# A transformer layer on one core: the second batch's routing woven four items to a task's step instead of two

## The chip, the cores and the metric

The kernel runs on one core of a Trainium2 chip. The metric is the time of one execution on the device, in microseconds (us); smaller is better. TensorE (PE in the rows) does the matrix products and transposes, VectorE (DVE), ScalarE (ACT) and GpSimd (POOL) work on what they leave, and SyncE (SP), ScalarE and GpSimd issue DMAs, which 16 DMA engines carry out.

## The reference

A layer on `x` of shape (2, 1024, 256), all in float32: attention with 16 heads of 128, then a mixture of experts.

```python
x = x + attention(layernorm(x), W_K, W_Q, W_V, W_O)       # causal, softmax, 16 heads
x = x + ffn(layernorm(x), ...)

# ffn: for each of the 2 * 1024 tokens
scores = sigmoid(x @ router.T)                 # 32 experts in 8 groups of 4
sc = scores + bias
group_scores = top2_of_each_group(sc).sum(-1)  # keep the 4 best groups
topk_idx = top_k(masked(sc), 8)                # 8 experts for a token
w = scores[topk_idx] / sum(scores[topk_idx]) * 2.5
out = sum_e c_e * (silu(x @ gate_e.T) * (x @ up_e.T)) @ down_e.T
shared = (silu(x @ sg.T) * (x @ su.T)) @ sd.T
return out + shared
```

## The kernel before

Attention runs first, in 16 head pairs (8 for each batch), and takes about the first 1024 us. Batch 0 is routed inside batch 1's attention. What follows is the mixture of experts: 112 **tasks** in this order: 8 tasks of batch 0's shared expert (128 tokens each), 48 of batch 0's routed rows, 48 of batch 1's routed rows, 8 of batch 1's shared expert. A routed task takes two tiles of 128 rows; a tile belongs to one expert. The 96 tiles of a batch lie in DRAM (`xs`), sorted by expert.

A task has four parts. **A** is gate and up (TensorE into `ps_s`, ScalarE's SiLU into `sg`, VectorE's product into `h`). **B** transposes `h` (TensorE into `ps_t`, ScalarE's copy `hT_hi`, VectorE's remainder `hT_lo`, L1459). **C** is down; shared tasks add it to `acc` (VectorE, L1467), routed ones copy it to `yq` (ScalarE, L1122), which is stored to `xs`. **E** transposes a routed task's rows from `xq` (ScalarE's `a_hi`, L1127; VectorE's `a_lo`, L1470). The function `step_items(n)` weaves them into a **step**: A of task n+2, E of task n+4, B of task n+1, C of task n. All four compute engines walk the same list, so an item inserted in it stands at its place on each engine. B of a task waits on TensorE for `hT_lo` of the task before.

Batch 1 is routed beside the first tasks. Its work is a list of 42 **items** in `after_attention`: N (norm), Y (transpose of the normed tokens), L and M (logits and scores), G0 to G9 (groups and top 8), K0 to K18 with Q, J and Z (ranks, slots of each token's rows, weights `ck`, the table of tile owners, and `need`). One goes ahead of the first step; the others are inserted into the steps. Item K6 writes `slots` (L1399), from which everything indirect is addressed, and K18 writes the owners (L1433).

GpSimd then issues 64 **scatters** of batch 1's normed tokens to `xs` (L632), and 128 **gathers** of the results, batch 0 and then batch 1 (L703), each of 128 rows of 256 floats. They are paced by the tasks: scatter i waits until task `SCATTER_FROM + i // 2` is done, gather i for task `GATHER_FROM + i // 2`. Gathers start when all scatters have landed (L711). They come in groups of eight, and each group first waits until the row quads that `need` names are stored. Batch 1's rows are first loaded in step 48. The gathered rows are added to `acc` by VectorE (F items, L1480): batch 0 two to a step from step 62 on, batch 1 eight to a step from step 104.

Expert weights stream through a ring of eight slots (L493, 0.79 MB a load, from SyncE's queue). A slot is loaded again when the expert in it is done, and SyncE tells TensorE that a load has landed (L482 for batch 0, L489 for batch 1). Row loads (L1081) and row stores (L1096) are issued by ScalarE.

Of the kernel before, what the change touches and what calls it, by code (L numbers as in the profile page):

```python
# [16 lines left out]
G, TOPG, TOPK = 8, 4, 8  # L17
# [5 lines left out]
NT = S // P  # L23
# [52 lines left out]
def items(order):  # L76

    return [(w[0], *(int(i) for i in w[1:].split(".")), *([0] * ("." not in w))) for w in order.split()]
# [22 lines left out]
TAIL = 36  # L101
COMBINE = NT + PT + 6
YQ, XQ, GATHERS = 4, 4, 62
SCATTER_FROM, GATHER_FROM = 15, 15 + NT * TOPK // 2


def task(g):
# [11 lines left out]
def step_items(n):  # L119


    result = [("A", n + 2, 0)] * (n + 2 < NTASK) + [("E", n + 4, 0)] * is_rows(n + 4)
    return result + [("B", n + 1, 0)] * (n + 1 < NTASK) + [("C", n, 0)]


def after_attention():


    extra = items("N3.0 Y2.1 N3.1 N3.2 N3.3 Y3.0 Y3.1 L1.0 L1.1 M1")
    extra += [("G", 1, n) for n in range(10)] + [("K", 1, 0), ("Q", 1, 0)]  # L130
    extra += [("K", 1, n) for n in range(1, 7)] + [("J", 1, 0), ("Z", 1, 0)]
    extra += [("K", 1, n) for n in range(7, 19)]
    result = [extra.pop(0), ("B", 0, 0)]
    for n in range(TAIL):
        step = step_items(n)
        for at in (1, 3) if n < 12 else (2,):
            if extra:
                step.insert(at, extra.pop(0))
        result += step
    assert not extra  # L140
    return result
# [23 lines left out]

START, PAIR, MIDDLE = items(START), items(PAIR), items(MIDDLE)
ROUTE, LAST = items(ROUTE), items(LAST) + after_attention()
SLOTS = woven(PAIR, [("G", 0, n) for n in range(10)] + [("K", 0, 0), ("Q", 0, 0)])
DISPATCH = woven(PAIR, [("K", 0, n) for n in range(1, 7)] + [("J", 0, 0), ("Z", 0, 0)]
# [1424 lines left out]
```

## Time and profile before

| | |
|---|---|
| median of 3 runs | 1421.4 us (1419.0 to 1421.77) |
| the profiled execution | 1423.6 us, span of its instructions 1421.8 us |
| TensorE busy | 1310.0 us, 92% of the span |
| VectorE busy | 964.5 us, 68% |
| ScalarE busy | 725.3 us, 51% |
| GpSimd busy | 609.0 us, 43% |
| mean DMA rate | 154 GB/s over the span |

The page gives busy times of the engines over the whole span, the span in 40 slices of 35.5 us, and the chain of work that ended last; the trace behind it gives the same for any stretch, and single instructions in order of time. Times in the rows are microseconds from the first instruction. "Idle" in brackets is the time in which the engine waited just before an instruction, and what ended the wait.

### The profile page before, as it was taken

Reading aid. Unit: us, or ns where it says so; the run is one execution under the profiler, and the core shown is the slowest. Engines: PE = TensorE matmul, PEld = TensorE weight load, DVE = VectorE, ACT = ScalarE, POOL = GpSimd, SP = SyncE. Lnnn points to the kernel's source line nnn. Section 1 sums busy time; section 2 is a strip of 40 time slices with the busy share of each in tenths; the row PEclk is TensorE's granted clock in tenths of the full one; section 3 lists DMA queues with packets and bytes.
Section 4 is the critical chain, followed back from the end, with each engine's and each line's share of the span. In section 5 each row is a group of like instructions: output and inputs, shape, how many; then the busy total and the mean of one; then the engine's idle time right before and its main releaser. Section 6 shows DMA issues by size and latency. Waiting matters only on the chain.

```text
span 1421.8 us, 29255 instructions
## 1 busy us (share of the span) xinstructions
PE 1310.0 (92%) x8754; PEld 1155.0 (81%) x8754; DVE 964.5 (68%) x2024; ACT 725.3 (51%) x1664; POOL 609.0 (43%) x571
## 2 busy tenths in 40 slices
PE   5999999999999798999899999999889897889993
PEld 4888888888888686878678888888768797888993
DVE  6667666666667868687876666666776752356757
ACT  2555555555555454454545555555445563555550
POOL 4644516445162452213134536441002664455576
PEclk9999999999999899999999999999999998999997
DMA  3344453444534350000001102020437998999972
GB/s 124 116 156 164 138 181 114 159 168 138 173 114 137 115 197 27 20 16 20 12 31 60 56 33 77 26 92 0 152 130 262 403 380 301 314 395 399 399 260 91
DMA packets 120184, 218.55 MB, mean 154 GB/s; under 512 B 9504, under 2 KB 91424, under 8 KB 120096
## 3 DMA queue, kind: packets, MB, share of 16 engines
q1 hardware_dynamic: 56688, 132.58, 26.6%
q10 hardware_dynamic: 51120, 51.26, 10.4%
q0 software_dynamic: 12288, 33.57, 6.6%
q8 instruction: 52, 0.85, 0.2%
q14 instruction: 36, 0.29, 0.1%
HBM read 121.42 MB, written 95.94 MB: 153 GB/s over the span
## 4 chain that ended last, share of the span: by engine, by line
PE 71%; DVE 11%; DMA 6%; issue 5%; ACT 3%; POOL 2%; ACTq 1%; SPq 1%; DVEq 0%; POOLq 0%
PE ps_s L734 7%; PE ps_t L794 7%; PE ps_s L735 7%; PE ps_s L736 7%; PE ps_x L734 6%; PE ps_x L736 5%; PE ps_x L735 5%; PE ps_z L734 5%; PE ps_z L736 5%; PE ps_z L735 5%; DMA ring<-ws 4%; PE ps_t L734 3%; PE ps_t L735 2%; PE ps_t L736 2%; PE ps_s L928 2%
## 5 line engine op out<-in xcount | busy, mean ns | idle before, releaser
L1054 ACT ACTIVATE prob<-ps_s,neg_max 128x128 f32<-128x128 f32 (+7 forms) x256 | 189.6, 742 | 299.7 <-DVE neg_max L1242 299.4
L1257 DVE TENSOR_TENSOR pT_lo<-ps_t,pT_hi 128x512 fp32r<-128x512 f32 (+2 forms) x320 | 191.6, 602 | 67.4 <-ACT pT_hi L1070 65.0
L1242 DVE TENSOR_REDUCE neg_max<-ps_s 128x1 f32<-128x128 f32 (+7 forms) x256 | 188.9, 750 | 10.3 <-PE ps_s L785 9.6
L794 PE MATMUL ps_t<-ident,prob 128*128 128x128 f32 x1152 | 180.4, 274 | 15.5 <-DVE pT_lo L1257 9.4
L1070 ACT ACTIVATE pT_hi<-ps_t 128x512 fp32r<-128x512 f32 (+2 forms) x320 | 165.2, 534 | 52.6 <-PE ps_t L794 50.1
L632 POOL DMA_INDIRECT xs<-xn,slots x128 | 126.5, 988 | 147.3 <-PE ps_z L736 102.1
L794 PEld LDWEIGHTS ps_t<-ident,prob 128*128 128x128 f32 x1152 | 140.4, 141 | 49.4 <-DVE pT_lo L1257 15.5
L559 POOL TENSOR_TENSOR a_hi<-raw_a,zero 128x512 fp32r<-128x512 f32 x32 | 33.4, 1043 | 283.8 <-PE ps_x L736 257.9
L734 PE MATMUL ps_s<-k_hi,q_hi 128*128 128x512 f32 (+2 forms) x384 | 148.4, 386 | 0.8 <-DVE k_lo L1237 0.4
L734 PE MATMUL ps_s<-ring,a_hi 128*128 x384 | 113.5, 296 | 24.4 <-SPq L482 9.8
L736 PE MATMUL ps_s<-k_hi,q_lo 128*128 128x512 f32 (+2 forms) x384 | 133.5, 348 | 0.0
L735 PE MATMUL ps_s<-k_lo,q_hi 128*128 128x512 f32 (+2 forms) x384 | 133.2, 347 | 0.0
L734 PE MATMUL ps_z<-pT_hi,v_hi 128*128 128x512 f32 (+2 forms) x320 | 131.4, 410 | 1.0 <-DVE pT_lo L1257 1.0
L1454 DVE TENSOR_TENSOR h<-sg,ps_s 128x256 f32<-128x256 f32 x112 | 46.9, 419 | 109.1 <-ACT sg L1104 109.1
L736 PE MATMUL ps_z<-pT_hi,v_lo 128*128 128x512 f32 (+2 forms) x320 | 115.8, 362 | 0.0
L735 PE MATMUL ps_z<-pT_lo,v_hi 128*128 128x512 f32 (+2 forms) x320 | 115.3, 360 | 0.0
L735 PE MATMUL ps_s<-ring,a_hi 128*128 x384 | 110.4, 288 | 0.0
L736 PE MATMUL ps_s<-ring,a_lo 128*128 x384 | 109.7, 286 | 0.0
L1272 DVE SCALAR_TENSOR_TENSOR acc<-ps_t,inv_sum,acc 128x256 f32<-128x256 f32 x256 | 107.1, 474 | 0.2 <-PE ps_t L736 0.2
L1104 ACT ACTIVATE sg<-ps_s 128x256 f32<-128x256 f32 x112 | 43.1, 385 | 119.8 <-PE ps_s L736 118.8
L734 PEld LDWEIGHTS ps_s<-ring,a_hi 128*128 128x128 f32 x384 | 74.3, 194 | 31.7 <-issue 31.3
L1232 DVE SCALAR_TENSOR_TENSOR q_lo<-ps_x,q_hi 128x512 fp32r<-128x512 f32 x64 | 44.2, 690 | 53.7 <-ACT q_hi L1045 53.6
(278 smaller groups left out, 3883.4 us busy)
## 6 DMA issues: line engine op xcount, KB each, us to landing
ring<-ws SPq DMA_DIRECT2D x60, 768.0 KB, 6.9
ws<-split_to SPq DMA_DIRECT2D x34, 768.0 KB, 4.1
xs<-taken SPq DMA_DIRECT2D x16, 1536.0 KB, 10.1
xq<-xs ACTq DMA_DIRECT2D x48, 512.0 KB, 11.8
xs<-yq ACTq DMA_DIRECT2D x48, 512.0 KB, 8.5
raw<-experts_dram SPq DMA_DIRECT2D x34, 384.0 KB, 4.6
raw_a<-w_a_dram SPq DMA_DIRECT2D x15, 512.0 KB, 10.4
raw_o<-w_o_dram SPq DMA_DIRECT2D x31, 128.0 KB, 4.0
```

The costliest lines, as they stand in the source:

```text
L632: pool.indirect_dma_start(xs[b], bass.IndirectOffsetOnAxis(ap=slots[b][:, t, k:k + 1], axis=0), xn[:, t, :], None).then_inc(s_xs[b], 16)
L734: pe.matmul(to, w_hi, m_hi, start=start, stop=False)
L735: pe.matmul(to, w_hi, m_lo, start=False, stop=False)
L736: return pe.matmul(to, w_lo, m_hi, start=False, stop=stop)
L794: last = pe.transpose(bank[:, j * P:(j + 1) * P], prob[c][:, j, n * P:(n + 1) * P], ident[:, :])
L1054: act.activation(prob[c][:, j, 0:width(r)], ps_s[r % 2][:, 0:width(r)], ACT.Exp, bias=neg_max[:, r:r + 1], accum_out=row_sum[:, c, j:j + 1 ...
L1070: act.activation(to, ps_t[m % 2][:, j * P:], ACT.Copy).then_inc(s_hi, 1)
L1232: dve.scalar_tensor_tensor(q_lo[a][:, at], bank[:, :], DH ** -0.5, q_hi[a][:, at].bitcast(F32), ALU.mult, ALU.subtract).then_inc(s_x_free, 1)
L1242: dve.tensor_reduce(neg_max[:, r:r + 1], ps_s[r % 2][:, 0:width(r)], AX.X, ALU.max, negate=True).then_inc(s_max, 1)
L1257: dve.tensor_tensor(lo, ps_t[m % 2][:, j * P:], hi.bitcast(F32), ALU.subtract).then_inc(s_bank_free, 1)
L1272: last = dve.scalar_tensor_tensor(to, ps_t[m % 2][:, j * D:(j + 1) * D], inv_sum[:, c, q:q + 1], to, ALU.mult, ALU.add)
L1454: dve.tensor_tensor(by[0], by[1], ps_gu[g % 2].rearrange("p (j m i) -> p j m i", j=2, m=2)[:, :, 1], ALU.mult).then_inc(s_h, 1)
```

## The change

Two edits. In `after_attention`, an item list of four places in the step is used for the first nine steps, and of two places after; before, it was two places for twelve steps and one after. The last item stands in step 11 instead of step 28, and K6 in step 6 instead of step 14. And `SCATTER_FROM` falls from 15 to 10, and with it `GATHER_FROM` from 47 to 42.

```diff
-SCATTER_FROM, GATHER_FROM = 15, 15 + NT * TOPK // 2
+SCATTER_FROM, GATHER_FROM = 10, 10 + NT * TOPK // 2
@@ def after_attention():
     result = [extra.pop(0), ("B", 0, 0)]
     for n in range(TAIL):
         step = step_items(n)
-        for at in (1, 3) if n < 12 else (2,):
+        for at in (1, 2, 4, 5) if n < 9 else (1, 3):
             if extra:
                 step.insert(at, extra.pop(0))
         result += step
```

On VectorE, in the kernel before, items G3 to G6 (L1321 to L1342) fill two steps:

```order
 L1321 TENSOR_TENSOR late_room<-group 128x512
 L1322 TENSOR_TENSOR late_room<-group 128x512
-L1470 TENSOR_TENSOR a_lo<-ps_s,a_hi 128x512
 L1325 TENSOR_TENSOR late_room<-late_room,earlier 128x512
 L1329 TENSOR_TENSOR late_room<-late_room 128x512
 L1459 TENSOR_TENSOR hT_lo<-ps_t,hT_hi 128x256
-L1467 TENSOR_TENSOR acc<-ps_t,acc 128x256
-L1454 TENSOR_TENSOR h<-sg,ps_s 128x256
 L1331 TENSOR_REDUCE rank<-late_room 128x64
 L1333 TENSOR_SCALAR kept<-rank 128x64
 L1336 TENSOR_TENSOR biased<-biased,kept 128x256
```

The lines with a minus stand there before and have gone to other places now: one `hT_lo` stands among the four items, and `h` and `acc` of the step between have moved out.

Further on, before, VectorE has one of the items K7 to K9 (L1407, L1410, L1413) in each step:

```order
L1470 TENSOR_TENSOR a_lo<-ps_s,a_hi 128x512
L1407 TENSOR_TENSOR late_room<-late_room,best 128x1024
L1459 TENSOR_TENSOR hT_lo<-ps_t,hT_hi 128x256
L1454 TENSOR_TENSOR h<-sg,ps_s 128x256
L1470 TENSOR_TENSOR a_lo<-ps_s,a_hi 128x512
L1410 TENSOR_TENSOR late_room<-late_room,coeff 128x1024
L1459 TENSOR_TENSOR hT_lo<-ps_t,hT_hi 128x256
L1454 TENSOR_TENSOR h<-sg,ps_s 128x256
L1470 TENSOR_TENSOR a_lo<-ps_s,a_hi 128x512
L1413 TENSOR_REDUCE ck<-late_room 128x32
L1459 TENSOR_TENSOR hT_lo<-ps_t,hT_hi 128x256
```

and now they stand with one `hT_lo` after three of them:

```order
L1407 TENSOR_TENSOR late_room<-late_room,best 128x1024
L1470 TENSOR_TENSOR a_lo<-ps_s,a_hi 128x512
L1410 TENSOR_TENSOR late_room<-late_room,coeff 128x1024
L1413 TENSOR_REDUCE ck<-late_room 128x32
L1459 TENSOR_TENSOR hT_lo<-ps_t,hT_hi 128x256
L1467 TENSOR_TENSOR acc<-ps_z,acc 128x256
L1454 TENSOR_TENSOR h<-sg,ps_s 128x256
L1407 TENSOR_TENSOR late_room<-late_room,best 128x1024
L1410 TENSOR_TENSOR late_room<-late_room,coeff 128x1024
L1470 TENSOR_TENSOR a_lo<-ps_s,a_hi 128x512
```

What moved: between two `hT_lo`, for which TensorE's B part waits, three or four items stand instead of one or two, and `acc` of a shared task (L1467) stands beside them, so these items have come to earlier tasks.

## Rows read from the trace of the kernel before

**Rows 1.** The page's 40 slices of 35.5 us, DMA: busy share in tenths

```profile
DMA  3344453444534350000001102020437998999972
```

**Rows 2.** Busy time by engine in stretches; the first line names the columns

```profile
core 0: us, PE busy (x) PEld busy (x) DVE busy (x) ACT busy (x) POOL busy (x), PEclk, DMA share, GB/s
1024.76:1075.06 50.30, 41.37 (x320) 36.70 (x318) 38.73 (x122) 22.75 (x47) 1.02 (x1) 1.00 0.47 168
1075.06:1088.00 12.94, 12.20 (x85) 11.67 (x86) 7.77 (x27) 6.50 (x15) 0.00 (x0) 0.87 0.45 156
...
1178.52:1210.05 31.53, 22.05 (x145) 20.92 (x145) 8.76 (x19) 10.79 (x25) 11.44 (x12) 0.84 0.79 278
1088.00:1197.20 109.20, 96.35 (x768) 91.72 (x766) 61.32 (x117) 59.06 (x130) 64.39 (x64) 0.97 1.03 382
1144.62:1147.38 2.76, 2.76 (x26) 2.76 (x26) 1.44 (x4) 1.85 (x5) 1.91 (x3) 1.00 1.06 384
```

**Rows 3.** VectorE in time: start, length, line; hT_lo of tasks 0, 12, 16, 29

```profile
1024.76 0.42 DVE L1459 TENSOR_TENSOR hT_lo<-ps_t,hT_hi 128x256 fp32r<-128x256 f32 x1 [0.16 <-ACT hT_hi L1114]
...
1075.06 0.42 DVE L1459 TENSOR_TENSOR hT_lo<-ps_t,hT_hi 128x256 fp32r<-128x256 f32 x1
...
1088.00 0.41 DVE L1459 TENSOR_TENSOR hT_lo<-ps_t,hT_hi 128x256 fp32r<-128x256 f32 x1
...
1130.96 1.20 DVE L1422 TENSOR_REDUCE owner<-late_room 1x32 f32<-1x1024 f32 x1
...
1133.26 0.15 DVE L1433 TENSOR_TENSOR owners<-bits,owner 1x6 int32<-1x6 f32 x1
1133.34 0.41 DVE L1459 TENSOR_TENSOR hT_lo<-ps_t,hT_hi 128x256 fp32r<-128x256 f32 x1
```

**Rows 4.** ScalarE in time: a row load's issue

```profile
1124.85 3.72 ACTq L1081 DMA_DIRECT2D xq<-xs  x1
```

**Rows 5.** The chain that ended last: start, length, what

```profile
1161.24 7.87 DMA ring<-ws
...
1179.43 8.05 DMA ring<-ws
...
1192.61 5.82 DMA ring<-ws
```

**Rows 6.** TensorE in time, two waits

```profile
1075.53 0.44 PE L940 MATMUL ps_t<-ident,h 128*128 128x128 f32 x2 [1.89 <-DVE hT_lo L1459]
...
1187.73 0.58 PE L734 MATMUL ps_s<-ring,a_hi 128*128 x1 [5.66 <-SPq L482]
```

**Rows 7.** GpSimd in time: first scatter, two gathers after waits, last gather

```profile
1088.37 1.04 POOL L632 DMA_INDIRECT xs<-xn,slots  x1 [58.12 <-PE ps_z L736]
...
1334.00 0.95 POOL L703 DMA_INDIRECT yg<-xs,slots  x1 [11.64 <-DMA xs<-yq]
...
1355.59 0.95 POOL L703 DMA_INDIRECT xT_hi<-xs,slots  x1 [1.48 <-DMA xs<-yq]
...
1414.38 0.95 POOL L703 DMA_INDIRECT yg<-xs,slots  x1 [0.30 <-issue]
```

**Rows 8.** VectorE in time: the last combines

```profile
1417.17 0.88 DVE L1480 SCALAR_TENSOR_TENSOR acc<-yg,ck,acc 128x256 f32<-128x256 f32 x2 [1.27 <-DMA yg<-xs,slots]
```

**Rows 9.** VectorE's groups from 1024.76 to 1133.5: K7 to K18's main operations

```profile
L1419 DVE TENSOR_TENSOR late_room<-end,number 1x1024 f32<-1x1024 f32 x3 | 3.7, 1228 | 0.0
L1422 DVE TENSOR_REDUCE owner<-late_room 1x32 f32<-1x1024 f32 x3 | 3.6, 1197 | 0.0
L1407 DVE TENSOR_TENSOR late_room<-late_room,best 128x1024 f32<-128x1024 f32 x2 | 2.4, 1216 | 0.0
L1410 DVE TENSOR_TENSOR late_room<-late_room,coeff 128x1024 f32<-128x1024 f32 x2 | 2.4, 1215 | 0.0
L1413 DVE TENSOR_REDUCE ck<-late_room 128x32 f32<-128x1024 f32 x2 | 2.4, 1208 | 0.0
```

**Rows 10.** Stretch table as in rows 2: one step

```profile
1076.74:1082.60 5.86, 5.62 (x34) 5.63 (x35) 2.06 (x6) 2.46 (x5) 0.00 (x0) 0.71 0.37 124
```

## Prediction

> **What bounds the kernel now.** I read the slices of the page first, to see where the change lies. The mixture-of-experts part (112 tasks, from about 1024 us on) has two regimes [rows 1]: until about 1090 us the DMA engines are far from full, and from there to about 1350 us their busy share stands at 0.8 or more in nearly every slice. The change moves work from the second regime into the first, and DMA traffic with it.
>
> Then I cut the part into stretches [rows 2], with the start of `hT_lo` of tasks 0, 12, 16 and 29 as mileposts [rows 3].
>
> - *Front, task 0 to task 12*: 50.3 us for 12 steps, VectorE busy 38.7 us of it, DMA share 0.47. A step's own work is less: one without a routing item takes 2.76 us, in which TensorE is busy throughout and VectorE 1.44 us [rows 2]. So the front is bound by VectorE and by the short chains of the norm, transpose and logit items, and a routing item costs there what VectorE needs for it.
> - *From 1088.0 to 1197.2*: DMA share 1.03 at 382 GB/s over 109.2 us [rows 2]. Expert weights (0.79 MB a load), row loads, row stores and batch 1's scatters share the engines. ScalarE shows the pressure: one of its DMA issues took 3.72 us [rows 4]. TensorE shows it at the end: a chain of weight loads of about 8 us each ran from 1161 us [rows 5], and TensorE waited 5.66 us for one [rows 6].
> - *Tail*: the last gather is issued at 1414.38 [rows 7] and the last combines start at 1417.17 [rows 8].
>
> **The change part by part.**
>
> *Seventeen more items before task 12.* Before, 24 woven items stand ahead of task 12's `hT_lo`, then one to a step until step 28. Now all 41 stand ahead of it. The 17 that come forward are K4 to K18, J and Z. Twelve of them are the big ones: K7 to K18, 3.7 + 3.6 + 2.4 + 2.4 + 2.4 = 14.5 us on VectorE [rows 9]. K18 goes on with five small operations: from the start of its reduction at 1130.96 to the next `hT_lo` at 1133.34 it takes 2.4 us, 1.2 more than the reduction [rows 3]. K4, K5, K6 and J stood in the stretch from 1075.06 to 1088.00: 7.77 us of VectorE less four steps' own 1.44 leaves 2.0 us [rows 2]. Z, two small operations, gets 0.4 by the pace of K18's five. Together 18.1 us of lengths; back to back, an instruction starts some 0.07 us before the one ahead ends (1133.34 against 1133.26 + 0.15 [rows 3]), so I take 17 us. Could the 11.6 us in which VectorE idles in the front (50.3 − 38.7) hide this? Most of that idle time lies in the chain N3, Y3, L, M at the start, where each item waits for another engine and the next item needs it; the 17 items come after that chain and cannot move into it. Bounds: +6 us if all idle time closed, +18 us if none overlapped. I take +17: task 12 at 1092.1 instead of 1075.1.
>
> *Tasks 12 to 16.* Without items the four steps take 4 × 2.76 = 11.0 us, where they took 12.9 (one ran with half the clock, below). Task 16 at 1103.1 instead of 1088.0: **15.1 us late**.
>
> *Scatters from task 10.* The first scatter waited until 1088.37 for task 15 [rows 7]. By the pace above task 10 ends near 1089 now, so the first scatter starts at the same moment as before: the front's delay eats the whole five tasks. What is gained is that the scatters end five tasks earlier relative to the tasks.
>
> *Tasks 16 to 47.* TensorE alone would make up time here: 13 steps from 1088.0 to 1133.34 took 45.3 us [rows 3], and at 2.76 us they would take 35.9. But the stretch to 1197.2 has its DMA engines full. Between the same two tasks the changed kernel moves the same weight loads, row loads and row stores, and in place of 64 scatters some 52 scatters and the first 12 gathers, which are as large (128 rows of 256 floats). So it cannot be much shorter than 109.2 us, and the lead that TensorE regains turns into waits for weights. One credit: the first gather must wait until all scatters have landed, so about three tasks (42 to 44) have no indirect transfer, 6 × 131 KB = 0.8 MB, at 382 GB/s **2 us**.
>
> *Tasks 48 to 103.* Nothing of the program differs but the gathers' place. Batch 0's last 32 and batch 1's first 8 run five tasks earlier; that takes ten gathers, 1.3 MB, out of tasks 79 to 83, in a stretch whose DMA share is full [rows 1]: at 382 GB/s **3.4 us**.
>
> *Tail.* Gathers of batch 1 do not follow the task count from their second group on: GpSimd waited 11.64 us for a stored row quad at 1334.00 and again at 1355.59 [rows 7], because `need` names rows that are stored late. Those waits stay at the same tasks, and after them GpSimd issues at its own rate. Moving the gate changes nothing: **0 us**.
>
> Sum: 15.1 − 2 − 3.4 = 9.7 us. The profiled execution took 1423.6 us (span 1421.8), 2.2 above the median of the runs, so 1433.3 there and **1431 us** as a median.
>
> A rule that would change the sum: the Trainium skill, "DMA: Bandwidth & Descriptors", Specifications, gives the fabric of a core a ceiling of 435 GB/s and HBM about 358 GB/s a core. The measured 382 GB/s [rows 2] is above the second figure, so by the trace that one is no limit here; by the first, the same 41.7 MB would fit into an estimated 96 us instead of 109, and nearly all of the delay could be made up. No stretch in these rows holds such a rate.
>
> **The rivals.**
>
> *A, the forecast (0.55)*: the front's loss stays, since DMA paces what follows. 1427 to 1437.
>
> *B, DMA is not the pace (0.18)*: weight loads are issued well ahead of need in tasks 16 to 36, so TensorE may run at 2.76 us a step while the loads lag. For it: the items in steps 17 to 28 stand between `a_lo` and `hT_lo`, so they lengthened the steps by themselves. Against it: the chain of loads from 1161 us shows no reserve at the end. Then task 29 comes at 1092.1 + 17 × 2.76 = 1139.0 instead of 1133.34, 5.7 late, less 3.4: 1424 (1421 to 1427).
>
> *C, the clock (0.14)*: with four items a step VectorE needs about 6 us (4 × 1.13 + 1.44), so TensorE idles some 3 us in each. Before, TensorE paused 1.89 us at 1075.53 [rows 6], and in the step after it the granted clock was 0.71 over 5.86 us [rows 10], part of it at 1.2 instead of 2.4 GHz; the step took 3.1 us more than 2.76. Three such steps more cost 9 us: 1440 (1437 to 1446). It decides where TensorE's work at the lower clock no longer fits under VectorE's.
>
> *D, faster (0.10)*: the six steps from 1178.52 to 1210.05 take 31.5 us [rows 2] instead of 16.6, through the late weight loads and the clock after them: 14.9 us are to be had. A load of the chain took 8.05 us among scatters and 5.82 us near their end [rows 5]. If the indirect queue is silent from task 42 on, because gathers come late, the loads of the chain take that time: nine of them, two in flight, 2.2 us less for each pair, some 10 us, and the stall with its slow clock is gone: 15.1 − 14.9 − 3.4 = −3.2, 1418 (1409 to 1419). It decides where the weights of tasks 46 to 48 land before TensorE asks. Against it: gathers may start at task 42 and are allowed to catch up.
>
> Beside D stands what the Trainium skill says in "DMA: Bandwidth & Descriptors", Queues, rings and completion order: an engine goes round the queues that have work, packet by packet, so a silent queue's share goes to the others. The two load times agree with it.
>
> That the change does not do what it says can be said for the gathers of batch 1 alone; it is in A.
>
> **How the numbers follow.** A is likeliest, so 1431. B and C bound the range, 1421 to 1441; what is left out is D and the upper end of C, under 2 in 10. Slower by over 0.2% (above 1424.2; 0.2% is about what a measurement of this kernel can tell from no change): A 0.54, C 0.14 and half of B, 0.09: 0.77. Within 0.2%: the rest of B and a little of D and A: 0.12. Faster: D and a remainder, 0.11.
>
> **What would show it.** Task 12's `hT_lo` near 1092 us (17 late); VectorE busy nearly throughout from task 3 to 12; the first scatter near 1089 us; the stretch from task 16 to task 48 about 107 us at a DMA share near 1; the stall on weights near task 48 still there; the last combine as far behind the last task as now. B would show task 29 near 1139 and fewer TensorE waits later; C a granted clock of 0.5 within the first 12 steps; D no pause of TensorE near task 48. The prediction is wrong if the idle time of the front takes in the items, or if the stretch from task 16 to 48 falls well under 105 us.

## The result and the profile after

The changed kernel takes **1441.08 us** (median of 7 runs, 1438.67 to 1443.91) against 1421.27 us for the kernel before (median of 8): a ratio of 1.0144, 95% interval 1.0131 to 1.0157. It is slower, as forecast, but by twice as much: 19.8 us instead of 9.7, and just above the range of 1421 to 1441. The profiled execution after took 1441.06 us with a span of 1439.3 (before 1423.6 and 1421.8), so the two traces differ by 17.5 us.

The page's slices after, to be laid beside [rows 1] (clock and DMA share in tenths):

```profile
PEclk9999999999999999999999999999879998989997
DMA  3345443554433360000011212020506999899983
```

Slice 30, from about 1043 to 1079 us, is the one to look at: its DMA digit is 0 and its clock digit is 7. In the kernel before, the thirtieth slice (1031 to 1066 us) had 3 and 9.

The stretch table of the kernel after, with the columns of [rows 2]; its limits are again starts of `hT_lo`: tasks 0 to 12, 2 to 3, 7 to 8, 12 to 16, 16 to 48, 48 to 103:

```profile
1026.52:1103.73 77.21, 54.45 (x322) 46.31 (x320) 57.33 (x155) 22.68 (x48) 4.50 (x5) 0.78 0.31 107
1038.16:1051.57 13.41, 12.08 (x58) 8.41 (x58) 4.19 (x9) 4.56 (x8) 0.00 (x0) 0.65 0.00 0
1077.85:1086.50 8.65, 7.13 (x45) 6.55 (x44) 5.58 (x9) 2.33 (x6) 0.00 (x0) 0.77 0.34 125
1103.73:1115.00 11.27, 10.57 (x88) 9.96 (x86) 5.66 (x13) 7.05 (x16) 6.25 (x8) 1.00 0.84 302
1115.00:1224.22 109.22, 95.95 (x765) 92.79 (x764) 46.85 (x97) 57.37 (x128) 61.22 (x64) 0.94 1.01 387
...
1224.22:1395.84 171.62, 158.06 (x1312) 155.39 (x1311) 102.93 (x227) 99.64 (x217) 90.84 (x95) 0.97 0.98 355
```

The same table of the kernel before, two stretches that [rows 2] does not have: tasks 2 to 3, and 48 to 103:

```profile
1031.73:1034.45 2.72, 1.34 (x6) 0.60 (x6) 2.33 (x7) 0.87 (x2) 0.00 (x0) 1.00 0.55 199
...
1197.19:1377.16 179.97, 162.44 (x1309) 158.36 (x1310) 102.36 (x227) 98.03 (x217) 101.38 (x106) 0.96 0.96 347
```

The mileposts give the whole account:

| stretch | before, us | after, us | difference | forecast |
|---|---|---|---|---|
| to task 0 | 1024.76 | 1026.52 | +1.8 | 0 |
| tasks 0 to 12 | 50.30 | 77.21 | **+26.9** | +17 |
| tasks 12 to 16 | 12.94 | 11.27 | −1.7 | −1.9 |
| tasks 16 to 48 | 109.19 | 109.22 | 0.0 | −2 |
| tasks 48 to 103 | 179.97 | 171.62 | −8.4 | −3.4 |
| task 103 to the end | 44.6 | 43.5 | −1.2 | 0 |

The front is the place. (The 1.8 us ahead of task 0 lie in a part that the change does not touch; task 0 came between 1024.2 and 1028.8 us in the fourteen executions read here.) VectorE's busy time in the front rose from 38.73 to 57.33 us, by 18.6; the seventeen items were priced at 18.1 of lengths, 17 back to back. The rest of the 26.9, **8.3 us, is VectorE idle**: 77.21 − 57.33 = 19.9 us, where it was 50.30 − 38.73 = 11.6. And the granted clock of the front fell from 1.00 to 0.78.

Where TensorE waits in the kernel after (start, length, what, in brackets the wait and what ended it; compare [rows 6]):

```profile
1033.05 1.31 PE L742 MATMUL ps_x<-ident,xn 128*128 128x128 f32 x4 [2.76 <-DVE xn L1213]
...
1066.40 0.37 PE L860 MATMUL ps_x<-seen,ones 128*128 128x256 bf16 x1 [5.03 <-DVE seen L1373]
...
1076.58 0.40 PE L868 MATMUL ps_x<-ident,best 128*64 128x128 f32 x1 [4.16 <-DVE slots L1399]
...
1219.17 0.57 PE L734 MATMUL ps_s<-ring,a_hi 128*128 x1 [6.18 <-SPq L482]
```

And where VectorE then waits:

```profile
1041.72 0.42 DVE L1513 TENSOR_SCALAR raw_a<-raw_a 32x512 f32<-32x512 f32 x1 [3.15 <-ACT raw_a L1148]
...
1045.62 0.42 DVE L1513 TENSOR_SCALAR raw_a<-raw_a 32x512 f32<-32x512 f32 x1 [3.48 <-ACT raw_a L1148]
...
1048.82 0.42 DVE L1454 TENSOR_TENSOR h<-sg,ps_s 128x256 f32<-128x256 f32 x1 [2.12 <-ACT sg L1104]
...
1081.69 0.42 DVE L1454 TENSOR_TENSOR h<-sg,ps_s 128x256 f32<-128x256 f32 x1 [2.55 <-ACT sg L1104]
```

The two lists are to be read in pairs. TensorE waits 2.76 us for the normed tokens (item Y; 0.72 us before) and its clock drops; then the logits (item L) run at half speed and VectorE waits 3.15 and 3.48 us for them. TensorE waits 4.16 us for the slots (item J), and then VectorE waits 2.55 us for the next task's `h`. Those are the steps from 1038.16, at a clock of 0.65, and from 1077.85, at 0.77, in the table. In the kernel before the step from task 2 to task 3 ran at 1.00; its logits come just after it, also at full clock, and there VectorE waited for the same two results:

```profile
1039.74 0.41 DVE L1513 TENSOR_SCALAR raw_a<-raw_a 32x512 f32<-32x512 f32 x1 [1.48 <-ACT raw_a L1148]
...
1042.45 0.41 DVE L1513 TENSOR_SCALAR raw_a<-raw_a 32x512 f32<-32x512 f32 x1 [1.96 <-ACT raw_a L1148]
```

GpSimd and the weights, to be laid beside [rows 7]: the first scatter, the first gather and the last gather.

```profile
1098.80 1.04 POOL L632 DMA_INDIRECT xs<-xn,slots  x1 [67.14 <-PE ps_t L736]
...
1205.41 0.99 POOL L703 DMA_INDIRECT yg<-xs,slots  x1 [8.01 <-PE ps_t L736]
...
1431.80 0.95 POOL L703 DMA_INDIRECT yg<-xs,slots  x1 [0.30 <-DVE acc L1480]
```

The first scatter is 10 us later than before. The stall on weights near task 48 is there as before, 6.18 us at 1219.17.

### The profile page after: what moved, and what is told of

The parts are those of the page before. It is cut to its first block, busy times and chain, and to the rows that moved or that the text cites. A ratio compares the mean times of both kernels' runs of the same rounds, so it can differ in the third digit from the quotient of the medians.

```text
span 1439.3 us, 29255 instructions
## 1 busy us (share of the span) xinstructions
PE 1317.7 (92%) x8754; PEld 1162.2 (81%) x8754; DVE 963.9 (67%) x2024; ACT 725.2 (50%) x1664; POOL 603.6 (42%) x571
## 4 chain that ended last, share of the span: by engine, by line
PE 71%; DVE 12%; DMA 6%; issue 4%; ACT 3%; POOL 2%; ACTq 1%; SPq 1%; DVEq 0%; POOLq 0%
PE ps_t L794 7%; PE ps_s L734 7%; PE ps_s L735 6%; PE ps_s L736 6%; PE ps_x L734 6%; PE ps_x L736 5%; PE ps_x L735 5%; PE ps_z L734 5%; PE ps_z L736 5%; PE ps_z L735 5%; DMA ring<-ws 4%; PE ps_t L734 3%; PE ps_t L735 2%; PE ps_t L736 2%; PE ps_s L928 2%
## 5 line engine op out<-in xcount | busy, mean ns | idle before, releaser
L632 POOL DMA_INDIRECT xs<-xn,slots x128 | 123.4, 964 | 150.6 <-PE ps_t L736 81.6
## 6 DMA issues: line engine op xcount, KB each, us to landing
xq<-xs ACTq DMA_DIRECT2D x48, 512.0 KB, 10.8
```

The source lines that it names most:

```text
L632: pool.indirect_dma_start(xs[b], bass.IndirectOffsetOnAxis(ap=slots[b][:, t, k:k + 1], axis=0), xn[:, t, :], None).then_inc(s_xs[b], 16)
```

## Experiments

The theory after the two traces: the seventeen items cost what VectorE needs for them; TensorE's waits between them let its clock fall, which makes the chains of Y, L and of J, Z longer (**clock**); and from task 16 on DMA sets the pace, so what is lost in the front is kept. The first rival (**chain**): the 8 us come from four items standing together, with nothing to cover work that goes from engine to engine, and the clock only goes with it. The second: the earlier scatters and gathers take part in the loss. The third is D of the prediction: the indirect queue slows the weight loads near task 48.

All runs in one table: the ratio is to the kernel before on the same chip, with its 95% interval, and the mileposts are `hT_lo` of the profiled execution, in us after that of task 0. The profiled executions of `w4_fill2`, `w4_gates15` and `w4_half_sc` took 4 to 5 us more than their medians.

| kernel | median, us | ratio | task 12 | task 16 | task 48 | task 111 |
|---|---|---|---|---|---|---|
| before | 1421.3 | 1 | 50.3 | 63.2 | 172.4 | 382.0 |
| changed kernel | 1441.1 | 1.0144 (1.0131 to 1.0157) | 77.2 | 88.5 | 197.7 | 398.9 |
| w4_fill1 | 1442.3 | 1.0154 (1.0129 to 1.0179) | 76.9 | 88.2 | 197.1 | 400.1 |
| w4_fill2 | 1444.5 | 1.0156 (1.0137 to 1.0174) | 81.9 | 93.1 | 202.2 | 405.4 |
| w4_gates15 | 1443.8 | 1.0150 (1.0130 to 1.0169) | 76.9 | 88.1 | 197.8 | 403.7 |
| w2_gates10 | 1420.7 | 0.9997 (0.9981 to 1.0012) | 50.4 | 63.0 | 173.8 | 376.3 |
| w4_fill_waits | 1437.0 | 1.0094 (1.0075 to 1.0113) | 71.5 | 82.6 | 191.1 | 394.1 |
| w2_then4 | 1443.0 | 1.0139 (1.0117 to 1.0162) | 71.1 | 87.0 | 195.7 | 398.1 |
| w4_half_sc | 1437.7 | 1.0091 (1.0065 to 1.0117) | 78.0 | 89.1 | 191.7 | 397.9 |
| w4_no_sc | 1430.8 | 1.0066 (1.0050 to 1.0081) | 77.5 | 88.6 | 187.6 | 387.3 |
| w2_until6 | 1420.6 | 0.9982 (0.9968 to 0.9996) | 46.3 | 58.6 | 171.2 | 379.7 |
| w2_until6_g51 | 1418.9 | 0.9984 (0.9970 to 0.9998) | 45.0 | 57.5 | 171.4 | 377.0 |
| w2_until6_g42 | 1416.5 | 0.9965 (0.9952 to 0.9978) | 46.5 | 58.9 | 171.3 | 373.4 |
| w2_until6_g42_fill | 1414.3 | 0.9946 (0.9929 to 0.9962) | 44.8 | 57.0 | 168.4 | 372.4 |

### The clock, filled in the wrong place

The gate-and-up products of tasks 3 to 11 of the changed kernel are repeated into the same bank, twice in `w4_fill1` and three times in `w4_fill2`:

```diff
 def gate_up(g):
-            for j in range(2):
+            for j in [0, 1] * (2 if 3 <= g <= 11 else 1):
```

> The changed kernel, but the gate-and-up products of tasks 3 to 11 are done twice into the same bank (the result is the same), some 1.4 us of TensorE work more in each of steps 1 to 9, where TensorE pauses. Theory (clock): these pauses let the granted clock fall to 0.5 for some 20 us of the front, which makes the logit and slot chains longer by about 7 us; with less of a pause part of the slow stretches goes, task 12 comes 72 to 76 us after task 0 instead of 77.2, total 1434 to 1440. Rival (chain): the 9 us come from short work that goes from engine to engine and has no cover when four items stand together, the clock is a by-product; then the front does not get shorter and the added work lies on the path in the logit chain: 77 to 82 us, total 1441 to 1446.

> As the run before, with the gate-and-up products of tasks 3 to 11 done three times, some 2.8 us of TensorE work more in each of steps 1 to 9. Theory (clock): the granted clock stays near 1 from task 0 to task 12, the front takes 68 to 73 us instead of 77.2, total 1432 to 1437. Rival (chain): the front takes 80 us or more, total 1444 to 1452.

Both missed what the clock theory gave: the front stayed at 76.9 us and grew to 81.9. Stretches of `w4_fill2`, columns as above (tasks 0 to 12, 7 to 8), and VectorE's longest wait in the second:

```profile
1025.80:1107.68 81.88, 71.62 (x538) 65.84 (x536) 57.44 (x155) 22.34 (x48) 4.52 (x5) 0.94 0.30 100
...
1079.19:1090.12 10.93, 10.93 (x86) 10.73 (x86) 5.61 (x10) 1.35 (x4) 0.00 (x0) 0.91 0.30 108
```

```profile
1085.29 0.42 DVE L1454 TENSOR_TENSOR h<-sg,ps_s 128x256 f32<-128x256 f32 x1 [4.81 <-ACT sg L1104]
```

The clock rose to 0.94, but the added products of task 9 stand on TensorE behind J, for which it waits, and ahead of the `h` for which VectorE waits: that wait grew from 2.55 to 4.81 us. In `w4_fill1` likewise the step from task 2 to 3 fell from 13.4 to 12.4 us, and the one from task 7 to 8 rose from 8.7 to 9.4. The runs pay with their own work on the path for what the clock gives, so they do not decide between the theories. I took the unchanged front of `w4_fill1` as a point for the chain rival, which the next run corrects.

### The clock, filled inside the waits

Idle products into `ps_x`, which is free there, ahead of the three waits:

```diff
                 elif kind == "Y":
+                    idle(12 if order is LAST and k == 3 and n == 0 else 0)
                     transpose_xn(norm_of(order, k), n, ps_x)
...
                 elif kind == "Q":
+                    idle(22 if k == 1 else 0)
                     count_ranks(k)
                 elif kind == "J":
+                    idle(18 if k == 1 else 0)
                     pe.wait_ge(s_slots, k + 1)
...
+        def idle(count):
+            for _ in range(count):
+                pe.matmul(ps_x[0:E, :], rw_hi[:, 0, :], xT_hi[:, 0, 0:NQ], start=True, stop=True)
```

> The changed kernel, with idle products into the free bank ps_x at three places where TensorE waits in the front: 12 ahead of the transpose Y3.0 (it waited 2.76 us for xn), 22 ahead of Q (5.03 us for seen) and 18 ahead of J (4.16 us for slots). They lie inside the waits, so they put nothing on the path. The granted clock should then stay near 1 there. Theory (clock): the front goes from 77 us to 70 to 73, total 1434 to 1437. Rival (chain; the runs with filled gate-and-up products point to it, in which the half-clock time fell from some 30 us to 14 and less and the front stayed at 77 and 82 us): what is lost is the time in which VectorE waits behind J, Z and L, M for work that TensorE takes in order; then the front stays at 74 to 77 us, total 1438 to 1441.

The front took 71.5 us (76.9 to 78.0 in the four executions with this weave and nothing added to TensorE), the median fell to 1437.0, and the interval of the ratio lies clear of the changed kernel's. Its stretches (tasks 0 to 12, 2 to 3, 7 to 8), and TensorE in the first and in the second group of six logit products:

```profile
1024.23:1095.77 71.54, 58.68 (x373) 45.59 (x371) 57.05 (x154) 22.50 (x48) 4.40 (x5) 0.93 0.34 115
1035.33:1046.28 10.95, 9.63 (x58) 6.68 (x58) 4.09 (x8) 4.55 (x8) 0.00 (x0) 0.85 0.01 2
1071.66:1078.63 6.97, 5.20 (x44) 4.76 (x42) 5.51 (x9) 2.33 (x6) 0.00 (x0) 1.00 0.46 162
```

```profile
1035.90 0.63 PE L735 MATMUL ps_x<-xT_lo,router_hi 128*32 128x512 f32 x1
1036.32 0.63 PE L736 MATMUL ps_x<-xT_hi,router_lo 128*32 128x512 f32 x1
...
1039.62 0.40 PE L735 MATMUL ps_x<-xT_lo,router_hi 128*32 128x512 f32 x1
1039.85 0.40 PE L736 MATMUL ps_x<-xT_hi,router_lo 128*32 128x512 f32 x1
```

The products of the second group start 0.23 us apart (1039.85 − 1039.62), at full clock; those of the first still start 0.42 us apart, at half. In the changed kernel both groups ran at half; this is its second:

```profile
1042.63 0.63 PE L735 MATMUL ps_x<-xT_lo,router_hi 128*32 128x512 f32 x1
1043.05 0.63 PE L736 MATMUL ps_x<-xT_hi,router_lo 128*32 128x512 f32 x1
```

VectorE's waits in `w4_fill_waits` at the three places that were 3.15, 3.48 and 2.55 us:

```profile
1038.89 0.41 DVE L1520 TENSOR_SCALAR raw_a<-raw_a 32x512 f32<-32x512 f32 x1 [3.15 <-ACT raw_a L1155]
...
1041.60 0.42 DVE L1520 TENSOR_SCALAR raw_a<-raw_a 32x512 f32<-32x512 f32 x1 [2.30 <-ACT raw_a L1155]
...
1073.81 0.42 DVE L1461 TENSOR_TENSOR h<-sg,ps_s 128x256 f32<-128x256 f32 x1 [1.39 <-ACT sg L1111]
```

The wait for the first group, whose clock stayed at half, is what it was; the waits behind products that now run at full clock are shorter. VectorE's busy time is the same (57.05 us), so its idle time fell from 19.9 to 14.5 us: **5.4 of the 8.3 us came back with the clock**. The other 2.9 remain, with the clock at 0.93. Some 1.2 of them are an estimate of what the half clock still costs in the first group (six products, 0.43 instead of 0.23 us each); whether the rest is the chain's own was not tested.

### Two items to a step at the start of the chain

```diff
-        for at in (1, 2, 4, 5) if n < 9 else (1, 3):
+        for at in (1, 3) if n < 5 else (1, 2, 4, 5):
```

> The changed kernel with two items to a step for the first five steps (the norm, transposes, logits and scores of the first chain stand as in the kernel before), then four. Theory: the first chain costs nothing more than before, what is lost in it (about 5 us) comes back: task 16 at 82 to 85 us after task 0 instead of 88.5, total 1434 to 1438. Rival (any four items in a step lose in the same measure): task 16 at 87 to 90 us, total 1439 to 1443.

A miss. The first chain cost what it cost before (task 5 at 24.1 us; 22.8 before, 39.7 in the changed kernel), but task 16 came at 87.0, and the total is that of the changed kernel. The loss went to later steps, and the clock with it. Stretches from task 7 to 8 and 12 to 16:

```profile
1062.96:1068.86 5.90, 1.96 (x10) 1.86 (x11) 4.71 (x20) 0.80 (x2) 0.00 (x0) 0.63 0.22 76
1097.43:1113.35 15.92, 11.91 (x85) 11.28 (x86) 10.08 (x22) 6.38 (x14) 5.82 (x7) 0.89 0.50 160
```

So it is not the norm and logit chain as such: with four items in a later step TensorE again has little of its own to do (1.96 us in 5.90), and its clock there is 0.63.

### The gates alone, and the weave alone

`w4_gates15` is the changed kernel with `SCATTER_FROM` at 15 again, `w2_gates10` the kernel before with it at 10.

> The four-item weave alone: scatters from task 15 and gathers from task 47, as before. Theory: the loss arises before the first scatter, so the front is as in the changed kernel (77 us to task 12), and only the 3.4 us that the earlier gathers were to give are lost: 1441 to 1445. Rival (the gates): the earlier scatters and gathers cost part of the loss by crowding the loads of weights; then 1433 to 1439.

> The gates alone: two items to a step as before, scatters allowed from task 10 and gathers from task 42. The slots of batch 1 are written in step 14, so the scatters start there, a step earlier than before, and run with less spacing at first. Theory: the front is as before (50.3 us), the earlier gathers give up to 3.4 us: 1417 to 1421. Rival (the gates cost): 1423 to 1429.

The weave alone gives the whole loss, the gates alone none: as the theory had it, and against the second rival. In the profiled executions tasks 48 to 103 took 171.6 and 172.9 us with gathers from task 42, and 180.0 and 176.2 us from task 47. Over all fourteen executions of the table the stretch took 170.1 to 176.6 us in the ten with gathers from task 42, and 176.0 to 180.0 in the four with later ones. So the earlier gathers help there by 5 to 7 us in these pairs, more than the 3.4 I had worked out, but single executions spread as widely. The medians show 1 to 3 us (1421.9 to 1420.7 on that chip, 1443.8 to 1441.1), and the intervals of the ratios overlap: a gain in the total is not shown.

### What paces tasks 16 to 48

In `w4_half_sc` every other scatter of batch 1 is left out, in `w4_no_sc` all of them (the waits for the scatters, not printed here, are fitted to that):

```diff
-            scatter(1, i)
+            scatter(1, i) if i % 2 == 0 else None
```

> The changed kernel without every other scatter of batch 1 (half of its rows are missing; the output is not the reference's). 32 scatters of 131 KB are 4.2 MB, at the 387 GB/s of this stretch 10.8 us. Theory (DMA paces tasks 16 to 48): the stretch takes 97 to 101 us instead of 109.2, total 1429 to 1434. Rival (TensorE's order or VectorE paces it): 107 to 110 us, total 1439 to 1442.

> The changed kernel without any scatter of batch 1 (its rows stay what they were; the output is not the reference's). With half of the scatters tasks 16 to 45 took 83.5 us instead of 90.6, and tasks 45 to 48 took 19 us as in all kernels so far. Theory: above TensorE's floor of 29 steps of 2.77 us (80.3 us) DMA sets the pace of tasks 16 to 45, and what is left after half of the scatters is nearly that floor: 80 to 82 us now; tasks 45 to 48 wait for a chain of weight loads that the ring's slots release, not for bandwidth, and stay at 17 to 20 us. Total 1433 to 1438. Rival (bandwidth alone paces both): tasks 45 to 48 shrink too, to 12 us or less, total 1425 to 1430.

Tasks 16 to 45 and 45 to 48, one fence for each kernel: the changed one, with half of the scatters, and with none:

```profile
1115.00:1205.59 90.59, 84.79 (x695) 82.02 (x693) 42.52 (x88) 51.81 (x116) 51.88 (x55) 0.98 1.04 396
1205.59:1224.22 18.63, 11.17 (x71) 10.77 (x72) 4.33 (x10) 5.56 (x12) 9.33 (x10) 0.75 0.88 342
```

```profile
1113.76:1197.26 83.50, 82.16 (x699) 80.73 (x698) 42.18 (x89) 53.47 (x117) 25.88 (x27) 1.00 1.03 385
1197.26:1216.35 19.09, 12.25 (x69) 11.77 (x69) 4.33 (x11) 5.25 (x12) 9.50 (x10) 0.73 0.90 336
```

```profile
1113.97:1195.67 81.70, 81.16 (x699) 80.55 (x698) 41.89 (x88) 53.85 (x117) 3.97 (x5) 1.00 0.98 356
1195.67:1212.99 17.32, 10.92 (x70) 10.25 (x68) 4.33 (x11) 5.56 (x13) 5.69 (x7) 0.80 0.92 337
```

For half of the scatters I had expected 10.8 us from their bytes; 6.6 came (109.2 to 102.6 us), 7.1 of it before task 45. The second run says why: with none, tasks 16 to 45 take 81.7 us, close to TensorE's own 80.3. So DMA traffic sets the pace only down to TensorE's floor, some 10 us below; taking away more than that buys nothing there. A scatter left out takes with it its bytes and an indirect transfer, and these runs do not tell the two apart. The DMA share is no sign of the limit here: it is still 0.98 with no scatter, where TensorE is busy 81.2 of 81.7 us. Tasks 45 to 48 stay at 17 to 19 us in all three. The loads of weights in tasks 45 to 48, from the chain of waits of `w4_no_sc`:

```profile
1195.26 7.73 DMA ring<-ws
...
1208.13 5.20 DMA ring<-ws
```

With no scatter in the kernel these loads still take 7.73 and 5.20 us (7.87, 8.05 and 5.82 in [rows 5]). So the scatters are not what makes them long. But the indirect queue was not silent: eight gathers were issued from 1190.08 to 1199.61, and others from 1208.98 on. That the loads are released by the ring's slots is only argued. The totals of both runs missed what was expected: 1437.7 lies above 1429 to 1434, and 1430.8 below 1433 to 1438.

### The other way: fewer items to a step

The kernel before with two items for six steps and then one. The slots are written later, so scatters go from task 21, three to a task:

```diff
-        for at in (1, 3) if n < 12 else (2,):
+        for at in (1, 3) if n < 6 else (2,):
...
-SCATTER_FROM, GATHER_FROM = 15, 15 + NT * TOPK // 2
+SCATTER_FROM, GATHER_FROM = 21, 47
...
-            behind_task(SCATTER_FROM + i // 2)
+            behind_task(SCATTER_FROM + i // 3)
```

> The other way: the kernel before with two items to a step for six steps only, then one; the slots are written in step 20, so scatters go from task 21, three to a task, and gathers from task 47 as before. Theory (VectorE's items make the front long, DMA paces what follows and can start sooner if the shared tasks are done sooner): task 16 some 8 us earlier than before (55 instead of 63 us after task 0), and as the same bytes follow, 3 to 8 us of that are kept: 1413 to 1418. Rival (the scatters, now three to a task in a stretch that is already full, give it back): 1420 to 1426.

```profile
1024.84:1071.16 46.32, 41.80 (x311) 37.22 (x310) 33.16 (x104) 21.11 (x44) 1.02 (x1) 0.96 0.49 165
...
1083.47:1196.06 112.59, 98.07 (x764) 93.08 (x763) 66.18 (x134) 59.15 (x129) 63.05 (x64) 0.95 1.00 374
```

These are the stretches from task 0 to 12 and 16 to 48. Task 16 came 4.6 us earlier than before (8 expected), and 3.4 of them went again in the stretch whose DMA is full (112.6 us instead of 109.2): the rival's outcome, 1420.6.

Two versions with other gates: gathers from task 42, which then start when the scatters have landed, and none before task 51 (`behind_task(max(51, GATHER_FROM + i // 2))`):

> Two items to a step for six steps, then one, scatters from task 21, three to a task, and gathers allowed from task 42, so that they start as soon as the scatters have landed, near task 47, and run up to three to a task. Theory: a few gathers leave the full stretch of tasks 79 to 83, 1 to 3 us less than with gathers from task 47: 1416 to 1420. Rival (they crowd the loads near task 48): 1421 to 1425.

> Two items to a step for six steps, then one, scatters from task 21, three to a task, and no gather before task 51 (they then catch up). The indirect queue is silent from about task 46 to 51. Rival D of the prediction: the loads of the chain before task 48 take the free share, tasks 45 to 48 shrink from 20.9 us by 5 to 10 us, total 1412 to 1416. Theory (the ring releases these loads one by one): 17 to 21 us, total 1419 to 1424.

The first is faster than both kernels, 0.9965 (0.9952 to 0.9978). The second was to test rival D, and does so only in part. Tasks 45 to 48 took 20.86 us with it and 20.91 in `w2_until6`, but there too the first gather (1196.64) comes behind that stretch, and in both scatters were issued in it until 1183.16 and 1183.52. So a queue silent throughout was not tried. The next loads, which started behind the last scatter (`w2_until6_g51`, then `w2_until6`):

```profile
1184.68 7.57 DMA ring<-ws
```

```profile
1184.83 6.58 DMA ring<-ws
```

The three loads ahead of them took 7.1 to 8.2 us in the one kernel and 8.1 to 8.3 in the other, so a silent queue was worth at most 1.7 us to a load here, and near nothing in the first.

Last, `w2_until6_g42` with idle products ahead of TensorE's four waits for weights, after the wait for the task's rows:

```diff
+                for _ in range({48: 22, 49: 8, 60: 16, 68: 20}.get(g, 0)):
+                    pe.matmul(ps_x[0:E, :], rw_hi[:, 0, :], xs_hi[g % 2], start=True, stop=True)
                 pe.wait_ge(s_w, second + (3 if b == 0 else 3 + E - RING))
```

> As the run before, with idle products on TensorE into the free bank ps_x ahead of its waits for weights at tasks 48, 49, 60 and 68 (22, 8, 16 and 20 of 512 columns; TensorE waited 5.8, 2.2, 4.0 and 5.7 us there and ran at half clock after). Theory (clock): the steps behind these waits run at full clock, 2 to 3 us less for each of the three places: 4 to 8 us less than the run before, 1410 to 1415. Rival (DMA paces what follows, so that the time saved is waited for elsewhere): 0 to 2 us less, 1416 to 1420.

Tasks 45 to 48 without and with the products:

```profile
1176.18:1196.17 19.99, 12.70 (x72) 12.30 (x73) 4.33 (x11) 5.38 (x12) 9.44 (x11) 0.74 0.91 351
```

```profile
1174.17:1195.93 21.76, 17.58 (x103) 13.31 (x104) 4.33 (x10) 5.25 (x12) 10.82 (x12) 0.92 0.93 365
```

The clock rose from 0.74 to 0.92, and the stretch got no shorter. The run is the fastest of all at 1414.3, but its interval overlaps that of the run before, so a gain from the products is not shown, and in this stretch there is none: behind the products TensorE still waited 0.51 and 3.53 us for weights, so what ends the stretch is a load, not TensorE.

## Why the prediction was wrong

The direction and the frame held: a front bound by VectorE, and a stretch paced by DMA after it that gives nothing back. The step that failed is the first term of the sum, "I take +17: task 12 at 1092.1 instead of 1075.1". It came to +26.9, above the bound of +18 that I had set for "none overlapped". Point by point:

- *Seventeen items, +17.* Their busy time was right: 18.6 us more on VectorE. What was wrong is the belief that the idle time of the front could at worst stay. It grew by 8.3 us. The items leave TensorE with little to do, it waits 2.76, 5.03 and 4.16 us, its clock falls, and the short chains behind run slower. Filling those waits gave back 5.4 us of idle; the cause of the other 2.9 stays open between the clock that is left and the chain.
- *"VectorE busy nearly throughout from task 3 to 12".* 46.07 of 52.16 us; the wait of 2.55 us lies there. The larger part of the idle time, 13.8 us, lies ahead of the reciprocal that ends the chain of Y, L and M (L1516, started at 1049.44). Before, VectorE idled 9.1 us up to the same instruction. So 4.7 of the 8.3 us arose in this chain, and 3.6 behind it.
- *Tasks 12 to 16, 1.9 us shorter*: 1.7. Right.
- *First scatter at the same moment.* It came at 1098.80, about 10 us later, which is what task 12 missed by.
- *Tasks 16 to 48.* That DMA paces them up to task 45 is shown by the runs with fewer scatters, and that the lag is kept by the table (25.3 us at task 16, 25.3 at task 48). Leads fared unevenly: of 4.6 us gained in `w2_until6` 1.2 were left at task 48, while the 5.9 us gained in `w4_fill_waits` were kept in full (6.6). `w2_until6` also starts its scatters at task 21 and issues three to a task; that this is the reason is not shown. The credit of 2 us did not come (109.22 us after 109.19).
- *Tasks 48 to 103, −3.4.* −8.4 in the traces. The sign agrees, and the executions with earlier gathers are the shorter ones; how much of the 8.4 is theirs is open, as executions with the same gates differ by up to 6.5 us. This second error hid part of the first: the first term was 9.9 us too small, the sum only 7.8 (17.5 against 9.7).
- *Tail, 0*: −1.2. Right within what two executions differ by.

Of the rivals, **C, the clock**, named what happened and its time, 1440 (1437 to 1446). The time is in part luck: C's 9 us stood on a sum whose other terms were also off, and of the 8.3 us of added idle 5.4 are traced to the clock. I gave it 0.14, and its point of decision was put as "where TensorE's work at the lower clock no longer fits under VectorE's", and by the average of a step it does fit. It does not where a chain returns to TensorE within the step. C's 9 us were three slow steps of 3.1 us; filling the waits gave back 5.7 us of the front. B fell: with fewer scatters tasks 16 to 45 got shorter, so DMA is the pace there. D's outcome did not come: TensorE still waited 6.18 us near task 48, though no indirect transfer was issued from 1197.4 to 1205.4 us, between the last scatter and the first gather. A queue silent over the whole chain of loads was not tried, so D's reason is weakened and not excluded.

The prediction weighed the Trainium skill's "DMA: Bandwidth & Descriptors", Specifications. The measured rate of tasks 16 to 45 is 396 GB/s, above the 358 GB/s a core and below 435, and the delay was not made up. "HBM Reference", Specifications (TRN2), in the Trainium skill says that a core that streams alone measures well above its share, about 425 GB/s; the trace agrees with the first half.

On the clock: the rows show the logits 0.43 us apart in the changed kernel, behind the 2.76 us wait, at the lower of the two levels (1.2 and 2.4 GHz); with that wait filled the second group ran 0.23 us apart and the first still 0.42. The Trainium skill, "TensorE: Matmul & The Clock Gate", Part 1, says that the default state is throttled and that activity releases the throttle; it gives 426.7 ns from start to start for 512 columns at the lower level and 215.7 ns at the full one. The trace agrees: both spacings are found here, 0.43 us and, a little above the figure, 0.23.

## What to carry to other kernels

Work added to one engine also has a price on its neighbours: where an engine that shares the chain gets long waits, count its slower clock into every short product that stands behind them, and bound idle time upward too. To test for this, put idle work inside the wait and ahead of nothing that is waited for; the same work in front of a product on the path hides what the clock gives. A stretch that is paced by DMA kept a delay here, and of two leads it ate one (3.4 of 4.6 us) and kept the other, so do not count a lead as won, look at where its transfers can leave it (earlier gathers, with a thinner weave, gave 0.9965), and stop counting bytes at the next engine's floor.

## What was not expected of the hardware

- Idle products bought clock in both places where they were put into waits, and time only in one: in the front 0.78 to 0.93 and 5.7 us less; at the weight waits near task 48 0.74 to 0.92, and 21.76 us instead of 19.99.
- Repeating products ahead of the work that is waited for brought the front's clock from 0.78 to 0.91 and 0.94, and no time at all.
- Half of the scatters were worth 7.1 us of tasks 16 to 45, and the other half 1.8 us (83.5 to 81.7).
